# Transformer layer on eight cores: a third group's probabilities turned by VectorE and transfers, and the last inverse roots moved to ScalarE

### Which function is being tuned?

```python
def _rmsnorm(x, alpha, gamma):
    x = x * jax.lax.rsqrt(jnp.mean(x * x, axis=-1, keepdims=True) + EPS)   # 1e-6
    return alpha * x + gamma
...
    q = split_heads(x @ wq + bq)
    k = split_heads(x @ wk + bk)
    v = split_heads(x @ wv + bv)
    scores = jnp.einsum('bhqd,bhkd->bhqk', q, k) * scaling
    scores = scores + attn_bias[:, None, :, :]          # attn_bias is adj
    attn = jax.nn.softmax(scores, axis=-1)
    ctx = jnp.einsum('bhij,bhjd->bhid', attn, v)
    ctx = ctx.transpose(0, 2, 1, 3).reshape(b, n, d)
    attn_out = ctx @ wo + bo
    x = _rmsnorm(x + attn_out, alpha1, gamma1)
    ff = jax.nn.silu(x @ w1 + b1) @ w2 + b2
    x = _rmsnorm(x + ff, alpha2, gamma2)
    return x
x = _layernorm(x + _L0_gnn_ref(x, adj, ...), axis=-1)   # eps 1e-5
```

### What was edited?

`TURNED` goes from groups 2 and 3 to groups 1, 2 and 3, with the key order of the inputs to match: group 1 has no more transposes on TensorE and no copies out of PSUM behind them, but four transposes on VectorE and eight transfers. The adj of group 1 has a place of its own in the buffer of x_gamma2, which is empty until then, and is loaded early; the loads of adj count on two semaphores by parity, and the first load of x_gamma2 waits until the scores of group 1 have their adj. In group 3 the two inverse roots become a Sqrt on ScalarE (with the epsilon as its bias) and a reciprocal on VectorE, and the high part of the last residual is made by ScalarE. All engines have new orders of steps and all tiles new banks. The orders are cut to the parts around the change here.

```diff
@@ -32,62 +32,62 @@
 SYNC_ORDER = """
-    adj.0:0 wo.0:1 xT.1:0 wo.0:2 rows.0:0 heads.0:0-1 ident.0:0 xT.2:0 wo.0:0 w1.0:2 w2.0:1 w1.0:1 heads.1:0-1 w1.0:0
-    adj.1:0 x1.0:0 ctx.0:0-1 xT.3:0 w2.0:2 w2.0:0 rows.0:1 ctx.0:2-3 x_gamma2.0:0 adj.2:0 heads.2:0-1 ctx.1:0-1 x1.1:0
...
+    wo.0:0 adj.0:0 xT.1:0 wo.0:2 rows.0:0 ident.0:0 heads.0:0-1 wo.0:1 xT.2:0 w1.0:0 w2.0:2 rows.0:1 adj.1:0
+    heads.1:0-1 x1.0:0 xT.3:0 w2.0:0 w1.0:1 ctx.0:0-1 w2.0:1 cross.1:0 heads.2:0-1 ctx.0:2-3 adj.2:0 x_gamma2.0:0
+    w1.0:2 cross.1:1 ctx.1:0-1 x1.1:0 cross.2:0 ctx.1:2-3 heads.3:0-1 adj.3:0 cross.2:1 ctx.2:0-1 x1.2:0 x_gamma2.1:0
...
 TENSOR_ORDER = """
...
-    scores.1:0@7,6 qk.2:4@0 probsT.0:1@4,2 v.1:0-1@3,1 qk.2:5@5 v.2:0-1@7,6 context.0:1@0 probsT.1:0@2,5
-    attention_out.0:0@4 scores.1:1@3,1 context.1:0@2 qk.3:0-2@5,0,3 attention_out.0:1@1 qk.3:3-5@5,0,3 probsT.1:1@4,1
-    scores.2:0-1@5,0,2,3 context.1:1@4 x1T.0:0-1@1,5 attention_out.1:0@0 up.0:0-11@1,5,7,6,1,5,7,4,6,1,5,2
...
+    scores.1:0@6,7 probsT.0:1@1,0 qk.2:4@2 v.1:0-1@3,5 context.0:1@4 qk.2:5@6 v.2:0-1@7,2 attention_out.0:0@1
+    scores.1:1@0,3 qk.3:0-3@6,4,5,0 attention_out.0:1@6 context.1:0@3 qk.3:4-5@4,1 v.3:0@6 x1T.0:0@5 scores.2:0@3,0
+    x1T.0:1@4 context.1:1@1 scores.2:1@5,3 up.0:0@4 attention_out.1:0@0 up.0:1-10@7,2,4,7,2,1,4,0,7,2
...
 SCALAR_ORDER = """
...
-    squares1.3:1 squares2.2:0 x1T_hi.3:0-1 squares2.2:1 silu.3:0-11 squares2.3:0-1
...
+    silu.3:9-11 last_hi.3:1 table.3:0
+    squares2.3:0 root3.3:0 squares2.3:1 root3.3:1
 VECTOR_ORDER = """
-    xT_split.1:0 v.0:0 add_adj.0:0 max.0:0 add_adj.0:1 max.0:1 xT_split.2:0 norm.0:0-1 v.0:1 w_lo.0:2 add_adj.0:2
-    max.0:2 w_hi.0:0 add_adj.0:3 probsT.0:0 max.0:3 norm.0:2 w_lo.0:5 ctxT_lo.0:0 norm.0:3 w_lo.0:4 add_adj.1:0-1
-    max.1:0-1 probsT.0:1 w_lo.0:3 norm.1:0-1 xT_split.3:0 v.1:0-1 w_hi.0:7 probsT.1:0 residual1.0:0 ctxT_lo.0:1
-    add_adj.1:2 max.1:2 add_adj.1:3 max.1:3 w_lo.0:6 norm.1:2 w_lo.0:8 residual1.0:1 norm.1:3 ctxT_lo.1:0
-    x1_scaled.0:0-1 probsT.1:1 x1.0:0-1 add_adj.2:0-1 max.2:0 x1T_lo.0:0-1 max.2:1 v.2:0-1 norm.2:0-1 turn.2:0-1
...
+    xT_split.1:0 v.0:0 w_lo.0:2 w_hi.0:0 add_adj.0:0 max.0:0 add_adj.0:1 max.0:1 xT_split.2:0 norm.0:0 v.0:1 norm.0:1
+    add_adj.0:2-3 max.0:2-3 probsT.0:0 w_lo.0:3 norm.0:2-3 ctxT_lo.0:0 add_adj.1:0-1 max.1:0-1 probsT.0:1 w_lo.0:8
+    norm.1:0-1 v.1:0 turn.1:0-1 w_lo.0:6 xT_split.3:0 w_hi.0:7 ctxT_lo.0:1 v.1:1 add_adj.1:2-3 max.1:2 residual1.0:0
+    max.1:3 w_lo.0:4 norm.1:2-3 residual1.0:1 turn.1:2-3 ctxT_lo.1:0 x1_scaled.0:0-1 x1.0:0-1 w_lo.0:5 x1T_lo.0:0
+    add_adj.2:0 x1T_lo.0:1 max.2:0 add_adj.2:1 max.2:1 v.2:0-1 norm.2:0-1 turn.2:0-1 hidden.0:0-1 hidden_hi.0:0-1
...
-    hidden_hi.3:9 hidden.3:10 hidden_lo.3:9 hidden.3:11 hidden_hi.3:10-11 hidden_lo.3:10 out.2:0-1 last.3:1 y2.3:0
-    z.3:0 y2.3:1 z.3:1 out.3:0-1
...
+    hidden_lo.3:10 z.2:1 out.2:0-1 y2.3:0 last.3:1 z.3:0 out.3:0 y2.3:1 z.3:1 out.3:1
 GPSIMD_ORDER = """
...
-    x1_b2.3:0 rstd3.2:0 rstd2.2:1 hidden_lo.3:0-7 rstd3.2:1 hidden_lo.3:11 x1_b2.3:1 rstd2.3:0 add_gamma2.3:0
-    rstd3.3:0 rstd2.3:1 rstd3.3:1
...
+    rstd2.2:1 hidden_lo.3:11 rstd3.2:0 x1_b2.3:0-1 rstd3.2:1 add_gamma2.3:0
@@ -121,7 +121,7 @@
     PAIRS = KD
     BANKS = 8
     QUARTERS = 4
-    TURNED = range(2, G)
+    TURNED = range(1, G)
     SPARE = DH // PAIRS
     assert DH + SPARE == 64 and HEADS == 2 * PAIRS + 2
 
@@ -178,6 +178,8 @@
         x1T_hi = sb("x1T_hi", [P, KD, NT], F32R)
         x1T_lo = sb("x1T_lo", [P, KD, NT], F32R)
         minus_half = sb("minus_half", [P, 1])
+        last_eps = sb("last_eps", [P, 2])
+        root = sb("root", [P, 2, TILES])
 
         mean_square = sb("mean_square", [P, 2, TILES])
         rstd = sb("rstd", [P, 2, TILES])
@@ -202,7 +204,7 @@
         xT_in = signal("xT_in", 16)
         x1_in = signal("x1_in", 16)
         x_gamma2_in = signal("x_gamma2_in", 16)
-        adj_in = signal("adj_in", 16)
+        adj_in = [signal(f"adj_in{odd}", 16) for odd in range(2)]
         heads_moved = signal("heads_moved", 16 * 2)
         context_moved = signal("context_moved", 16 * 2 * TILES)
         out_stored = [signal(f"out_stored{t}", 16) for t in range(TILES)]
@@ -267,7 +269,10 @@
         eps3_added = signal("eps3_added", TILES)
         last_residual_hi_done = signal("last_residual_hi_done")
         last_residual_split = signal("last_residual_split")
-        last_eps_added = signal("last_eps_added")
+        last_root2_done = signal("last_root2_done", TILES)
+        last_root3_done = signal("last_root3_done", TILES)
+        last_rstd2_done = signal("last_rstd2_done", TILES)
+        last_rstd3_done = signal("last_rstd3_done", TILES)
         out_ready = signal("out_ready", TILES)
 
 
@@ -317,6 +322,10 @@
             if g in TURNED:
                 return crossed.sem, crossed.at(g - TURNED[0], 16 * QUARTERS * (t + 1))
             return pt_done.sem, pt_done.at(g, t + 1)
+
+        def adj_of(g):
+
+            return x_gamma2[:, :, 0:P] if g == 1 else adj[:, :, :]
 
         def tokens(t):
             return slice(t * P, (t + 1) * P)
@@ -397,9 +406,9 @@
                 sp.dma_start(xT[:, :, :], group(xT_d, g, k=KD)).then_inc(xT_in.sem, 16)
 
             def load_adj(g, _):
-                if g > 0:
+                if g > 1:
                     sp.wait_ge(scores_biased.sem, scores_biased.at(g - 1, 2 * TILES))
-                sp.dma_start(adj[:, :, :], group(adj_d, g, k=TILES)).then_inc(adj_in.sem, 16)
+                sp.dma_start(adj_of(g), group(adj_d, g, k=TILES)).then_inc(adj_in[g % 2].sem, 16)
 
             def load_x1(g, _):
 
@@ -413,6 +422,8 @@
 
                 if g > 0:
                     sp.wait_ge(z_done.sem, z_done.at(g - 1, TILES))
+                else:
+                    sp.wait_ge(scores_biased.sem, scores_biased.at(1, 2 * TILES))
                 sp.dma_start(x_gamma2[:, :, :], group(x_d, g, k=TILES)).then_inc(x_gamma2_in.sem, 16)
 
             def move_heads(g, odd):
@@ -788,6 +799,33 @@
                 act.wait_ge(half_z_done.sem, half_z_done.at(g, f + 1))
                 nc.scalar.activation(hT[:, f % RING, :], half_z[:, f % RING, :], ACT.Tanh).then_inc(tanh_done.sem, 1)
 
+            def last_residual_hi(g, t):
+
+                act.wait_ge(qk_done.sem, qk_done.at(g, QK))
+                act.wait_ge(v_done.sem, v_done.at(g, TILES))
+                nc.scalar.copy(ident_r, ident[:, :])
+                act.wait_ge(x1_b2_done.sem, x1_b2_done.at(g, t + 1))
+                nc.scalar.copy(last_hi, x1_b2[:, t, :]).then_inc(last_residual_hi_done.sem, 1)
+
+            def load_root_table(_, t):
+
+                nc.scalar.activation(root[:, 0, t : t + 1], last_eps[:, 0:1], ACT.Sqrt)
+
+            def last_root2(t):
+
+                act.wait_ge(squares2_done.sem, squares2_done.at(G - 1, t + 1))
+                nc.scalar.activation(
+                    root[:, 0, t : t + 1], mean_square[:, 1, t : t + 1], ACT.Sqrt,
+                    bias=last_eps[:, 0:1] if t == TILES - 1 else 0.0,
+                ).then_inc(last_root2_done.sem, 1)
+
+            def last_root3(_, t):
+
+                act.wait_ge(moments_done.sem, moments_done.at(G - 1, t + 1))
+                nc.scalar.activation(
+                    root[:, 1, t : t + 1], moments[:, t, 1:2], ACT.Sqrt, bias=last_eps[:, 1:2]
+                ).then_inc(last_root3_done.sem, 1)
+
             def squares2(g, t):
                 if (g, t) == LAST:
                     act.wait_ge(down_done.sem, down_done.at(g, t + 1))
@@ -795,11 +833,13 @@
                     nc.scalar.activation(
                         y2[:, t, 0:D], bank("down", g, t)[:, 0:D], ACT.Square, scale=D**-0.5, accum_out=mean_square[:, 1, t : t + 1]
                     ).then_inc(squares2_done.sem, 1)
-                    return
+                    return last_root2(t)
                 act.wait_ge(y2_done.sem, y2_done.at(g, t + 1))
                 nc.scalar.activation(
                     bank("down", g, t)[:, 0 : D + 1], y2[:, t, :], ACT.Square, scale=D**-0.5, accum_out=mean_square[:, 1, t : t + 1]
                 ).then_inc(squares2_done.sem, 1)
+                if g == G - 1:
+                    last_root2(t)
 
             for half in range(2):
                 act.wait_ge(first_qk_in[half].sem, 16)
@@ -815,7 +855,8 @@
 
             steps = {
                 "w_hi": split_next_hi, "qk": evacuate_qk, "exp": exponentials, "probsT": evacuate_probsT,
-                "ctxT_hi": context_hi, "squares1": squares1, "x1T_hi": x1T_high, "silu": silu_parts, "squares2": squares2,
+                "ctxT_hi": context_hi, "squares1": squares1, "x1T_hi": x1T_high, "silu": silu_parts, "squares2": squares2, "root3": last_root3,
+                "last_hi": last_residual_hi, "table": load_root_table,
             }
             for name, g, n, _ in in_order(SCALAR_ORDER):
                 steps[name](g, n)
@@ -853,6 +894,8 @@
 
             def prepare_constants():
```

(83 more changed lines are left out.)

20 lines of the change are left out of this document (4 added, 16 removed).

### What does the profiler show before the change?

One profiled execution on the slowest core, in us unless ns is written; L12 is line 12 of the kernel. 1 busy time (PEld: TensorE's weight loads), 2 busy tenths in 40 slices (PEclk: granted clock), 3 DMA queues, 4 the chain that ended last, 5 costly groups with the idle time before them and its releaser, 6 DMA issues.

```text
span 192.6 us, 3904 instructions; the slowest of 8 cores (190.6 to 192.6 us)
## 1 busy us (share of the span) xinstructions
PE 182.2 (95%) x1418; PEld 176.7 (92%) x1418; DVE 153.0 (79%) x324; ACT 107.8 (56%) x315; POOL 73.4 (38%) x84
## 2 busy tenths in 40 slices
PE   7698999999999999999999999999999999999950
PEld 7698899998999999989999999999999999999950
DVE  1285589899999887997889999889597785688653
ACT  3254589883993965980776557336547225664110
POOL 2000202030715464503009962144873752474431
PEclk9999999999999999999999999999999999999996
DMA  5967896999340423015003410334204100200202
GB/s 106 238 184 223 168 303 219 284 203 334 121 139 24 123 56 77 2 26 134 0 2 72 104 42 3 63 121 109 85 6 124 56 4 0 82 3 0 82 0 82
DMA packets 12147, 19.27 MB, mean 100 GB/s; under 512 B 1504, under 2 KB 9952, under 8 KB 12128
## 3 DMA queue, kind: packets, MB, share of 16 engines
q1 hardware_dynamic: 12128, 19.02, 35.6%
HBM read 13.77 MB, written 1.57 MB: 80 GB/s over the span
## 4 chain that ended last, share of the span: by engine, by line
PE 88%; DMA 5%; ACT 1%; issue 1%; SPq 1%; DVE 0%; POOLq 0%; POOL 0%; ACTq 0%
PE psum L509 74%; PE psum L632 4%; PE psum L606 4%; DMA xT<-xT_in 4%; PE psum L558 2%; PE psum L616 2%; DMA qkT_last<-qkT 2%; PE psum L655 1%; ACT qkT L731 1%; POOLq L133 0%; SPq L425 0%; POOL rstd L1098 0%; ACT y L795 0%; DVE y L1021 0%; SPq L487 0%
## 5 line engine op out<-in xcount | busy, mean ns | idle before, releaser
L509 PE MATMUL psum<-x1T_hi,w_hi 128*128 128x256 f32 x162 | 45.5, 281 | 0.0
L509 PE MATMUL psum<-x1T_hi,w_lo 128*128 128x256 f32 x162 | 45.2, 279 | 0.0
L509 PE MATMUL psum<-x1T_lo,w_hi 128*128 128x256 f32 x162 | 45.2, 279 | 0.0
L1088 POOL TENSOR_TENSOR hT_lo<-hT,hT_hi 128x256 fp32r<-128x256 f32 x36 | 28.9, 815 | 41.3 <-DVE hT_hi L965 41.3
L509 PE MATMUL psum<-w_hi,hT_hi 128*128 128x384 f32 x96 | 32.9, 342 | 0.0
L785 ACT ACTIVATE half_z<-psum,cols_scaled 128x256 f32<-128x256 f32 x48 | 22.7, 472 | 17.8 <-POOL hT_lo L1088 10.5
L509 PE MATMUL psum<-w_hi,hT_lo 128*128 128x384 f32 x96 | 32.3, 336 | 0.0
L509 PE MATMUL psum<-w_lo,hT_hi 128*128 128x384 f32 x96 | 32.2, 336 | 0.0
L737 ACT ACTIVATE probs<-probs,neg_max 128x128 f32<-128x128 f32 x64 | 25.0, 395 | 10.9 <-DVE neg_max L895 10.8
L509 PEld LDWEIGHTS psum<-x1T_hi,w_hi 128*128 128x128 f32 x162 | 30.4, 188 | 0.3 <-issue 0.2
L957 DVE SCALAR_TENSOR_TENSOR hT<-hT,half_z 128x256 f32<-128x256 f32 x48 | 23.7, 509 | 8.9 <-ACT hT L789 8.6
(11 more groups left out here) (105 smaller groups left out, 388.2 us busy)
## 6 DMA issues: line engine op xcount, KB each, us to landing
stage<-w_in SPq DMA_DIRECT2D x6, 768.0 KB, 8.7
probsT<-probs SPq DMA_DIRECT2D x16, 128.0 KB, 2.8
stage<-watt_in SPq DMA_DIRECT2D x8, 192.0 KB, 6.3
x<-x_in SPq DMA_DIRECT2D x4, 384.0 KB, 4.1
x_gamma<-x_in SPq DMA_DIRECT2D x4, 384.0 KB, 3.5
out<-y SPq DMA_DIRECT2D x8, 192.0 KB, 1.9
xT<-xT_in SPq DMA_DIRECT2D x3, 384.0 KB, 5.2
rows<-rows_in SPq DMA_DIRECT2D x1, 960.0 KB, 12.2
```

The lines of the kernel that those rows point to most:

```text
L509: done = nc.tensor.matmul(out, left[a](step), right[b](step), start=first and n == 0 and m == 0, stop=last and n == len(steps) - 1 and m == 2,
L1088: nc.gpsimd.tensor_tensor(hT_lo[:, f, :], hT[:, f % RING, :], plain(hT_hi[:, f, :]), ALU.subtract).then_inc(hT_lo_by_pool.sem, 1)
```

### How fast was the old version?

| | before |
|---|---|
| time, median of 3 runs | 196.3 us (195.49 to 198.47) |
| the profiled execution | 194.35 us, its slowest core's span 192.6 us |
| busy, share of the span | PE 95%, DVE 79%, ACT 56%, POOL 38% |
| the chain that ended last | PE 88%, DMA 5% |
| TensorE, first scores to last matmul | 20.75 to 185.81 us from the span's start |
| TensorE's first `up` step | from 63.07 us |
| transfers of turned probabilities (probsT<-probs) | 2.8 us median from issue to landing |
| VectorE's wait for the first scores | 2.83 us, ends at 21.29 us |

### Did it help?

Change in run time: +0.61%.

The changed kernel takes 197.26 us (median of 18 runs), the kernel before 196.28 us in the same series; the ratio is 1.0061 (95% interval 1.0042 to 1.0080). It is 0.6% slower, though inside the stated range of 192.3 to 197.3 us, at its edge. Two of the 18 runs, of 213.92 and 215.54 us, fell in a slower state of the chip and are not in the ratio.

The account below looks back on a forecast made before the run. The prediction took TensorE to bound the kernel, with VectorE nearly as full where the change acts. Sum: 196.3 - 1.2 (transposes) - 0.6 (tail) = 194.5 us, with 192.3 to 197.3 us in 8 of 10 cases.

Parts of the forecast that it names:

- TensorE keeps 1.2 of the 1.9 us: Ahead of the first up step: sixteen group 1 transposes leave TensorE, 1.9 us; new waits take part, 1.2 us is kept.
- VectorE's extra work: VectorE, group 1: loses two copies of 0.68 us, gains four transposes of 0.70 us, 1.4 us more.
- They can all come back to the end only if TensorE gets no new wait: TensorE, group 1: the 1.9 us of removed transposes shorten the end fully only without a new TensorE wait.
- The way to a slower kernel that I named: Group 1's transfers queue behind weight loads, take 8 us, hold VectorE; first up step 5 us late, about 199 us; slower by over 2%: 0.07.
- A later interleaving has some slack: After the first up step: slack in a later interleaving was the reason given for taking 1.2 us of 1.9 us as kept.
- The tail: End of the kernel: two GpSimd powers of about 0.63 us become Sqrt and reciprocal, saving 0.6 us together.

### Why was the prediction wrong?

The prediction was 194.5 us, 0.9% faster; measured was 0.6% slower (ratio 1.0061, interval 1.0042 to 1.0080). Of its steps:

**The main cause of the outcome: the eight new transfers of group 1's probabilities.** Against the kernel before, the mean span of cores 0 to 3 was 1.6 us longer with them and, with them alone taken out, 0.3 us shorter (191.81 and 192.13 us): the whole loss was gone. With four steps moved (the input of group 2 loaded earlier, one weight split later, the last part of w1 loaded earlier, the last residual split earlier) it was 0.5 us longer with them and 1.2 us shorter without; with the move of group 1's last heads ahead of a large load too, 1.2 us longer and 0.3 us shorter. So they cost 1.9, 1.7 and 1.5 us, of it 0.9, 1.2 and 0.9 us between the second scores of group 1 and the first up step. (The last pair is 1.3 us, and 0.6 us in that stretch, without the runs and the cores at a lower granted clock. What is taken out is the issues on SyncE's queue as well as the landing; the two were not tried apart. Each is compared with the kernel before on its own chip, the changed kernel with the 192.0 us that the kernel before had on the others, since on its own chip there is one such run; only the last pair ran on one chip.)

**"TensorE keeps 1.2 of the 1.9 us": the step that failed.** It kept none. I priced the new path by VectorE's busy time, found 0.7 us less work ahead of the first up step beside TensorE's 1.9 us, and took a part of the difference as TensorE's wait, a part that I chose and did not work out. But it is the length of the path that counts, not the work on it: softmax, two turns of 0.6 us, four issues of SyncE at 0.6 us each, 2.7 us (median) from an issue to its landing, and only then the context, in place of 0.9 us of transposes and a copy of 0.7 us. For the second tile it was 6.6 to 7.2 us from the end of the softmax to the context on seven cores and 8.0 us on one. TensorE had only about as much other work to put there, so it stood still 0.5 to 1.8 us for the landing on five of the eight cores, 0.6 us in the mean of all. The first tile's transfers landed 4.4 us or more ahead of their context, and TensorE did not wait for them. VectorE's extra work was not the limit: with the transfers out and the loads moved, leaving out the turns as well changed that stretch by nothing (16.48 us both times).

**"They can all come back to the end only if TensorE gets no new wait"**: the waits were not the whole of it. With neither turns nor transfers for group 1 and the four steps moved, TensorE's waits between the second scores of group 1 and the first up step were 0.1 us, and the stretch still took 16.48 us, before 16.53 us. One batch of transposes (0.97 us) was gone from it, and its other steps were 0.9 us longer under the new order, without a wait. So of the 2.3 us that the changed kernel lost in this stretch 1.4 us belong to the transfers and the late load of w1 together, and 0.9 us to neither. Why the steps grew is open.

**The way to a slower kernel that I named**, new transfers that hold VectorE, had the right place and the wrong condition and price. I asked for transfers of 8 us behind the weight loads and a first up step 5 us late. They took 2.7 us in the median, as in the groups that were turned already, and were too late all the same: the stretch ahead of the first up step grew by 1.4 us. VectorE's additions of adj waited for them too, 0.2 to 0.4 us at a time on six cores and 1.7 us on one.

**A second path that I left out.** The new orders load the last part of w1 behind the adj of group 2, which has to wait until group 1's scores have theirs. ScalarE, in its written order, waits for that part and so empties TensorE's banks late: up to 1.2 us ahead of the scores of group 2. It ends at about the same time as the transfers. With four steps moved, this one among them, the stretch stayed at 17.64 us (17.92 us), without the transfers alone it was 17.03 us, with both 16.48 us.

**The first half of the attention.** TensorE had eight transposes less between the first scores and the second scores of group 1 and took 28.49 us, before 28.35 us. So about 1.1 us was lost there. TensorE's waits in it were 0.8 us on a core, before 0.2 us; they hang on late loads: the input of group 2, the split of w1 on ScalarE, and the move of group 1's last heads behind that split. Each of them could be moved away, others took their place, and none of the eight kernels that were tried came below 27.9 us. Which order of loads would free it is open.

**"A later interleaving has some slack"** failed too: from the first up step to the last down products 117.67 us became 117.73 us. What is late at the first up step is late at the end.

**The last residual** was not in the sum. The new order puts its low part behind a step of VectorE that waits for a store; TensorE took 0.50 us longer over its last products. With that step moved forward the 0.50 us were back.

**The tail was right.** I forecast 0.6 us; from TensorE's last matmul to the end of the span 6.79 us became 6.16 us, 0.63 us. With the last residual's step moved forward it was 6.27 to 6.32 us in five kernels, so the new roots themselves are worth about 0.5 us. The last power on GpSimd and VectorE's wait for it, before:

```profile
188.96 0.71 POOL L1105 TENSOR_TENSOR rstd<-rstd,minus_half 128x1 f32<-128x1 f32 x1 [1.74 <-DVE rstd L1017]
...
189.71 0.48 DVE L1021 TENSOR_SCALAR y<-y,moments,rstd 128x384 f32<-128x384 f32 x1 [0.44 <-POOL rstd L1105]
```

and the Sqrt and the reciprocal in its place, in two views of the changed kernel:

```profile
192.09 0.29 ACT L825 ACTIVATE root<-moments,last_eps 128x1 f32<-128x1 f32 x1 [1.83 <-DVE moments L1055]
```

```profile
192.41 0.16 DVE L1064 RECIPROCAL rstd<-root 128x1 f32<-128x1 f32 x1 [0.36 <-ACT root L825]
192.61 0.48 DVE L1068 TENSOR_SCALAR y<-y,moments,rstd 128x384 f32<-128x384 f32 x1
```

The Sqrt is 0.29 us, estimated was 0.25 us. The load of its table (1283 ns in the trace) stands at 182.8 us, while TensorE still has its last products to do, and costs nothing. The Trainium skill, page "ScalarE: Activation LUTs", section "What ACT_TABLE_LOAD costs", states about 1283 ns for the load itself, and the trace agrees; it adds about 1380 ns for a drain, which does not show here: the step ahead of the load ends 0.02 us before it, and the first Sqrt starts 0.02 us behind it.

The Trainium skill, page "VectorE: DVE Perf Modes", section "The three transpose paths", says that VectorE turns 32x32 blocks only and TensorE a full 128x128 tile. The trace agrees: each turned tile here needed four transfers behind its turns. On the path of the second tile the two turns are 1.2 us, and the issues and the landing about 4.7 us.
